# A graph network's edge sums in paired tiles, and its last normalization from the top node group down

### Which function is being tuned?

```python
dst = minimum((100000 * uniform(50000) ** 2.0).astype(int32), 99999)   # then sorted; src drawn evenly
...
for W, b in ((W0, b0), (W1, b1), (W2, b2)):            # three edge convolutions
    feat = concatenate([x[dst], x[src] - x[dst]], -1)
    agg = segment_max(relu(feat @ W + b), dst, n)
    x = concatenate([x, where(isfinite(agg), agg, 0.0)], -1)
x = x.reshape(n, 64, 4).max(-1)
...
y = layernorm(x + above)                               # "y1" in the kernel
agg = segment_sum(edge_weight[:, None] * y[dst], src, n)
o = agg @ weight + bias
o = o / maximum(norm(o), 1e-12)
out = layernorm(y + o)
```

### What does the change do?

Both tiles of a pair (0 and 1, 2 and 3) now go to one table: tiles 0 and 1 to the first, 2 and 3 to the second. The matrix of equal sources has three 128x128 blocks for each pair, so that an edge of the pair's first tile is also summed with the second tile's, and a repeat anywhere in the pair goes to a dummy row. An add waits only for the pair of the chunk before on its table. The scaled `y1` rows are made on ScalarE, four activations per chunk, and not on VectorE. The scatters are one stream of 392 in the order in which the chunks are made, 12 ahead of the first add, one per chunk between the adds and the rest in the last stage. The last stage takes the node groups from the top down; the table tiles (four deep) come free after the sum, the rows of `y1` (six deep) after the store, and the scratch tiles have buffers of their own.

```diff
-Y_EARLY = 1
+Y_FILL = TPC * Z_LATE
...
-        eq = [carve(CH) for _ in range(2)]
+        eq = [carve(6 * P).rearrange("p (k b f) -> p k b f", k=2, b=3) for _ in range(2)]
         sr = [carve(CH) for _ in range(4)]
-        eqm = carve(CH)
+        eqm = carve(6 * P).rearrange("p (k b f) -> p k b f", k=2, b=3)
...
-        F_DEEP = 5
+        F_DEEP, A_DEEP = 6, 4
         place[0] = 0
-        grp = [[carve(NPP * F), carve(NPP * G), carve(NPP * G)] for _ in range(F_DEEP)]
+        f_agg = [[carve(NPP * G) for _ in range(2)] for _ in range(A_DEEP)]
+        f_row = [carve(NPP * F) for _ in range(F_DEEP)]
+        f_s1 = [carve(NPP * G) for _ in range(2)]
+        f_s2 = carve(NPP * F)
...
             return RP if isinstance(n, int) and n == NG else P
+
+        def parts_f(n):
+            return parts_of(NG - n)
...
-                u = n % F_DEEP
-                if n >= F_DEEP:
-                    sp.wait_ge(f_out[u], 16 * (n // F_DEEP))
+                a = n % A_DEEP
+                if n >= A_DEEP:
+                    sp.wait_ge(f_sum, n - A_DEEP + 1)
+                    sp.wait_ge(f_mean, 2 * (n - A_DEEP) + 1)
                 for q in range(2):
-                    sp.dma_start(grp[u][1 + q][0:parts_of(n), :], group(agg_d[q], n)).then_inc(f_in[u], 16)
+                    sp.dma_start(f_agg[a][q][0:parts_f(n), :], group(agg_d[q], NG - n)).then_inc(f_in[a], 16)
...
-                rows_in = [sp.value_load(need_i[0:1, q * (NG + 1) + n:q * (NG + 1) + n + 1],
-                                         min_val=16 * uses(q) * Y_EARLY + 16 * (TPC - Y_EARLY),
-                                         max_val=16 * TPC * uses(q)) for q in range(4)]
+                rows_in = [sp.value_load(need_i[0:1, q * (NG + 1) + NG - n:q * (NG + 1) + NG - n + 1],
+                                         min_val=16 * TPC, max_val=16 * TPC * uses(q)) for q in range(4)]
                 for q in range(4):
                     sp.wait_ge(q3["d_y"][q], rows_in[q])
                     sp.nop(nofuse=True)
                 u = n % F_DEEP
-                sp.dma_start(grp[u][0][0:parts_of(n), :], group(y1_d, n)).then_inc(f_yin[u], 16)
+                if n >= F_DEEP:
+                    sp.wait_ge(f_out[u], 16 * (n // F_DEEP))
+                sp.dma_start(f_row[u][0:parts_f(n), :], group(y1_d, NG - n)).then_inc(f_yin[u], 16)
...
             def add(m, j):
-                if m > 0 or j >= 2:
-                    gp.wait_ge(q3["d_add"][j % 2], 16 * (2 * m + j // 2))
-                gp.indirect_dma_start(agg_d[j % 2][:, :], bass.IndirectOffsetOnAxis(ap=add_i[m % 4][:, j:j + 1], axis=0),
-                                      ga[m % 4][:, j * G:(j + 1) * G], None, compute_op=ALU.add).then_inc(q3["d_add"][j % 2], 16)
-
-            def scatter(chunk, j, done):
+                if m > 0 and j % 2 == 0:
+                    gp.wait_ge(q3["d_add"][j // 2], 32 * m)
+                gp.indirect_dma_start(agg_d[j // 2][:, :], bass.IndirectOffsetOnAxis(ap=add_i[m % 4][:, j:j + 1], axis=0),
+                                      ga[m % 4][:, j * G:(j + 1) * G], None, compute_op=ALU.add).then_inc(q3["d_add"][j // 2], 16)
+
+            def scatter(at):
+
+                i, j = at // TPC, at % TPC
+                chunk = at_chunk(3, i)
+                if j == 0:
+                    gp.wait_ge(q3["ys_ready"], i + 1)
+                    if i >= 4:
+                        gp.wait_ge(q3["d_y"][i % 4], 16 * TPC * (i // 4))
                 gp.indirect_dma_start(y1_d[:, :], index(dst_s, 0, chunk, j), xl[:, (chunk * TPC + j) * F:(chunk * TPC + j + 1) * F],
-                                      None, bounds_check=N - 1, oob_is_err=False).then_inc(done, 16)
-
-            for n in range(NCH + Z_LATE):
-                m = n - Z_LATE
-                if m >= 0:
-                    gp.wait_ge(q3["ga_ready"], m + 1)
-                    gp.wait_ge(q3["add_i"], m + 1)
-                    add(m, 0)
-                    add(m, 1)
-                if n < NCH:
-                    gp.wait_ge(q3["y_ready"], 3 * n + 3)
-                    for j in range(Y_EARLY):
-                        scatter(at_chunk(3, n), j, q3["d_y"][at_chunk(3, n) % 4])
-                if m >= 0:
-                    add(m, 2)
-                    add(m, 3)
+                                      None, bounds_check=N - 1, oob_is_err=False).then_inc(q3["d_y"][i % 4], 16)
+
+            for at in range(Y_FILL):
+                scatter(at)
+            for m in range(NCH):
+                gp.wait_ge(q3["ga_ready"], m + 1)
+                gp.wait_ge(q3["add_i"], m + 1)
+                add(m, 0)
+                add(m, 1)
+                scatter(Y_FILL + m)
+                add(m, 2)
+                add(m, 3)
             gp.nop(nofuse=True).then_inc(phase_done, 1)
 
 
-            for chunk in range(NCH):
-                gp.wait_ge(q3["d_y"][chunk % 4], 16 * Y_EARLY * uses(chunk % 4) + 16 * (TPC - Y_EARLY) * (chunk // 4))
-                for j in range(Y_EARLY, TPC):
-                    scatter(chunk, j, q3["d_y"][chunk % 4])
+            for at in range(Y_FILL + NCH, NT):
+                scatter(at)
...
+            def rows3(n, k, u):
+                w = u % 2
+                act.wait_ge(q3["y_ready"], 2 * n + 1)
+                act.nop(nofuse=True)
+                for j in range(TPC):
+                    ins = act.activation(xl_at(3, n)[:, j, :], yy[u][:, j * F:(j + 1) * F], ACT.Copy,
+                                         scale=st3[w][:, 3 * TPC + j:3 * TPC + j + 1])
+                ins.then_inc(q3["ys_ready"], 1)
+
+            stepped(act, [(fill3, 0), (project3, 2), (sum3, 4), (square3, 1), (root3, 1), (rows3, 2)], NCH, 4)
...
 
 
             def square1_f(n):
-                u, m = n % F_DEEP, parts_of(n)
+                u, m = n % F_DEEP, parts_f(n)
                 act.wait_ge(f_sum, n + 1)
-                act.activation(byf(grp[u][1], G)[0:m, :, 0:F], f_psum[n % 4][0:m], ACT.Square).then_inc(f_sq1, 1)
+                if n >= 2:
+                    act.wait_ge(f_nrm, n - 1)
+                act.activation(byf(f_s1[n % 2], G)[0:m, :, 0:F], f_psum[n % 4][0:m], ACT.Square).then_inc(f_sq1, 1)
...
             def square2_f(n):
-                u, m = n % F_DEEP, parts_of(n)
+                u, m = n % F_DEEP, parts_f(n)
                 act.wait_ge(f_h, n + 1)
-                act.activation(byf(grp[u][2][:, 0:NPP * F])[0:m], f_psum[n % 4][0:m], ACT.Square).then_inc(f_sq2, 1)
+                if n >= 1:
+                    act.wait_ge(f_var, n)
+                act.activation(byf(f_s2)[0:m], f_psum[n % 4][0:m], ACT.Square).then_inc(f_sq2, 1)
...
-                act.dma_start(group(out, n), grp[u][0][0:parts_of(n), :]).then_inc(f_out[u], 16)
+                act.dma_start(group(out, NG - n), f_row[u][0:parts_f(n), :]).then_inc(f_out[u], 16)
...
                 pe.nop(nofuse=True)
-                for j in range(TPC):
-                    last = nc.tensor.matmul(p_p[w][:, j * G:(j + 1) * G], eq[w][:, j * P:(j + 1) * P],
-                                            zs[w][:, j * G:(j + 1) * G], start=True, stop=True)
+                for k in range(2):
+                    a, b = zs[w][:, 2 * k * G:(2 * k + 1) * G], zs[w][:, (2 * k + 1) * G:(2 * k + 2) * G]
+                    out_a, out_b = p_p[w][:, 2 * k * G:(2 * k + 1) * G], p_p[w][:, (2 * k + 1) * G:(2 * k + 2) * G]
+                    nc.tensor.matmul(out_a, eq[w][:, k, 0, :], a, start=True, stop=False)
+                    nc.tensor.matmul(out_a, eq[w][:, k, 1, :], b, start=False, stop=True)
+                    last = nc.tensor.matmul(out_b, eq[w][:, k, 2, :], b, start=True, stop=True)
                 last.then_inc(q3["sum_ready"], 1)
...
-                pe.wait_ge(f_in[u], 32 * (n // F_DEEP) + 32)
+                a, m = n % A_DEEP, parts_f(n)
+                pe.wait_ge(f_in[a], 32 * (n // A_DEEP) + 32)
...
-                                                byf(grp[u][1 + q], G)[0:m, at:at + NPP // 2, 0:F], start=q == 0, stop=q == 1)
+                                                byf(f_agg[a][q], G)[0:m, at:at + NPP // 2, 0:F], start=q == 0, stop=q == 1)
...
-            v.tensor_scalar(n_first[0:NCH, :], n_first[0:NCH, :], n_firstd, None, ALU.is_gt).then_inc(n_made, 1)
+            link(v.tensor_scalar(n_slotf, n_slotf, 0.0, 16.0 * TPC, ALU.is_equal, ALU.mult), c_v)
+            v.tensor_scalar(n_first[0:NCH, :], n_first[0:NCH, :], n_lastd, None, ALU.is_le).then_inc(n_made, 1)
             ve.wait_ge(n_made, 2)
-            for q in range(4):
-                v.tensor_scalar(need_i[:, q * (NG + 1):(q + 1) * (NG + 1)], psum[0:1, 2, q * (NG + 1):(q + 1) * (NG + 1)],
-                                16.0 * (TPC - Y_EARLY), 16.0 * Y_EARLY * uses(q), ALU.max, ALU.add)
+            v.tensor_scalar(need_i[:, :], psum[0:1, 2, 0:4 * (NG + 1)], 16.0 * TPC, None, ALU.max)
...
-                eq3 = byf(eq[w], P)
```

(89 more changed lines are left out.)

2 lines of the change are left out of this document (removed).

### What does the profiler show before the change?

One profiled execution on the slowest core, in us unless ns is written; L12 is line 12 of the kernel. 1 busy time (PEld: TensorE's weight loads), 2 busy tenths in 40 slices (PEclk: granted clock), 3 DMA queues, 4 the chain that ended last, 5 costly groups with the idle time before them and its releaser, 6 DMA issues.

```text
span 3579.3 us, 46411 instructions
## 1 busy us (share of the span) xinstructions
PE 2099.6 (59%) x7496; PEld 1075.4 (30%) x7496; DVE 2322.7 (65%) x4600; ACT 904.3 (25%) x1814; POOL 2513.7 (70%) x2369
## 2 busy tenths in 40 slices
PE   4980005777767777778899855444444443146663
PEld 1220002222223333333233255444444443012221
DVE  5991006777657777767778777666666663058886
ACT  0002304555543333321111122222222221012222
POOL 5777766777757777767777657777777777777720
PEclk9995557888878888867766755555555555567886
DMA  4629925666657888867777744444444443158874
GB/s 167 217 74 316 356 82 153 180 188 185 184 159 205 211 212 211 209 170 217 211 207 210 201 92 77 69 69 69 69 69 68 68 68 30 53 194 271 283 272 160
DMA packets 547314, 581.86 MB, mean 163 GB/s; under 512 B 332692, under 2 KB 351039, under 8 KB 547246
## 3 DMA queue, kind: packets, MB, share of 16 engines
q1 hardware_dynamic: 215530, 247.18, 23.5%
q10 hardware_dynamic: 212548, 260.06, 21.4%
q0 software_dynamic: 119168, 73.96, 15.4%
HBM read 336.87 MB, written 235.06 MB: 160 GB/s over the span
## 4 chain that ended last, share of the span: by engine, by line
POOL 50%; issue 22%; DMA 12%; PE 10%; DVE 4%; ACT 1%; SPq 1%; POOLq 1%; ACTq 0%; DVEq 0%
POOL work L531 30%; POOL agg L574 15%; POOL y_d L578 5%; DMA work<-agg 2%; PE psum L1080 2%; DMA out_dram<-work 2%; DMA work<-xpos,src_g 2%; PE psum L1015 2%; PE psum L1014 2%; PE psum L1003 1%; DMA work<-table,first_g 1%; DMA work<-table,last_g 1%; PE psum L976 1%; DVE work L1265 1%; DMA work<-in_x_dram 1%
## 5 line engine op out<-in xcount | busy, mean ns | idle before, releaser
L1265 DVE TENSOR_TENSOR_SCAN work<-work,psum 64x512 f32<-64x512 f32 x582 | 728.2, 1265 | 166.4 <-PE psum L1015 115.9
L574 POOL DMA_INDIRECT agg<-work x392 | 627.7, 1601 | 208.9 <-issue 102.4
L976 PE MATMUL psum<-ident,work 64*128 64x64 f32 x1960 | 243.1, 265 | 460.9 <-DVE work L1265 457.8
L578 POOL DMA_INDIRECT y_d<-xl,dst_s x392 | 391.1, 998 | 153.0 <-issue 114.7
L531 POOL DMA_INDIRECT work<-in_x_dram,dst_g x392 | 379.4, 968 | 143.2 <-issue 118.8
L531 POOL DMA_INDIRECT work<-table,last_g x392 | 370.0, 944 | 139.2 <-issue 115.2
L531 POOL DMA_INDIRECT work<-xpos,src_g x392 | 370.0, 944 | 134.3 <-issue 112.4
L531 POOL DMA_INDIRECT work<-table,first_g x392 | 370.0, 944 | 133.8 <-issue 115.5
L1080 PE MATMUL psum<-work,ident 128*128 128x512 f32 (+1 forms) x392 | 251.8, 802 | 291.8 <-DMA work<-agg 269.6
L976 PEld LDWEIGHTS psum<-ident,work 64*128 64x128 f32 x1960 | 183.9, 166 | 778.4 <-issue 778.4
L960 PE MATMUL psum<-ident,work 128*128 128x128 f32 x392 | 73.0, 317 | 402.0 <-ACT work L721 303.8
(11 more groups left out here) (155 smaller groups left out, 3531.6 us busy)
## 6 DMA issues: line engine op xcount, KB each, us to landing
work<-same_d SPq DMA_DIRECT2D x392, 128.0 KB, 3.3
work<-agg SPq DMA_DIRECT2D x96, 520.0 KB, 4.7
work<-in_x_dram ACTq DMA_DIRECT2D x72, 512.0 KB, 5.5
agg<-fill ACTq DMA_DIRECT2D x49, 520.0 KB
agg<-fill ACTq DMA_DIRECT2D x98, 260.0 KB
xpos<-work ACTq DMA_DIRECT2D x48, 528.0 KB, 5.0
part_d<-work ACTq DMA_DIRECT2D x98, 256.0 KB
table<-work ACTq DMA_DIRECT2D x196, 128.0 KB
```

The costliest lines, as they stand in the source:

```text
L574: gp.indirect_dma_start(agg_d[j % 2][:, :], bass.IndirectOffsetOnAxis(ap=add_i[m % 4][:, j:j + 1], axis=0), ga[m % 4][:, j * G:(j + 1) * G ...
L578: gp.indirect_dma_start(y1_d[:, :], index(dst_s, 0, chunk, j), xl[:, (chunk * TPC + j) * F:(chunk * TPC + j + 1) * F], None, bounds_check= ...
L976: last = nc.tensor.transpose(bank[:, j * F:(j + 1) * F], rows_t[0:F, j * P:(j + 1) * P], ident[0:F, 0:F])
L1265: v.tensor_tensor_scan(back(out_[0:F, :], l), back(flags[0:F, :], l), back(data[0:F, :], l), start, ALU.add, ALU.max).then_inc(done, 1)
```

### How long did it take before?

| what | value |
|---|---|
| time, median of 3 runs | 3586.29 us (3569.23 to 3588.35) |
| the profiled execution's own time | 3581.06 us |
| its span | 3579.3 us |
| TensorE, VectorE, ScalarE, GpSimd busy | 59%, 65%, 25%, 70% of the span |
| chain that ended last, by engine | GpSimd 50%, issue 22%, DMA 12%, TensorE 10%, VectorE 4% |
| chain, GpSimd's lines | gathers (L531) 30%, adds to the tables (L574) 15%, scatters to `y1` (L578) 5% |

### What was predicted before the run?

GpSimd was taken to pace the edge-sum stage, and group work or the remaining scatters the last stage; 3586 less 90 us and 140 us gave 3356, predicted as 3355 us, range 3290 to 3430.

### What happened to the run time?

The kernel now needs 5.1% less time.

The changed kernel took 3402.64 us (median of 4 runs, 3396.77 to 3403.66) against 3583.81 us before (4 runs): a ratio of 0.949, 95% interval 0.947 to 0.951, 181 us less. The forecast was 3355 us, 3290 to 3430.

A forecast was written before the change was run, and what follows sets the result against it.

The forecast's parts named there:

- 90 us forecast: Edge-sum stage: saving counted from GpSimd's add waits going, at most 115 us, with VectorE's wider masks mostly absorbed.
- 110 scatters already made: Start of the last stage: these scatters cover nearly half the groups from the top down, leaving 282.
- these waits go, the add's 1.6 us and the issue gaps stay: Edge-sum stage, GpSimd: waits for an earlier add to land, 1.18 us per chunk, vanish; the rest of the add's time remains.
- bound of 115 us: Edge-sum stage: the most that removing GpSimd's waits for landed adds could save over 98 chunks.
- VectorE's longer work: Edge-sum stage: wider masks, 1.4 us more per chunk less 0.4 us for scaling, mostly absorbed by 2.4 us of waiting.
- 1.4 us more per chunk: Edge-sum stage, VectorE: estimated cost of wider masks, three operations of about 0.69 us becoming seven.
- The rival that these masks would make VectorE the limit at 12.5 us per chunk: Edge-sum stage: 245 us more, last stage saving only 105, giving 3726 us; slower by over 0.5% had chance 0.03.
- the credit given to moving the scaling: Edge-sum stage: 0.4 us per chunk off VectorE because ScalarE takes the scaling.
- 390 us forecast: Last stage: ends after some 390 us against 529 before, 140 us saved.
- work starts at once: Last stage: from the top down, groups need not wait at the start because scatters already made cover nearly half of them.
- 370 us of group work after a short start: Last stage: 50 groups at about 7.4 us each take 370 us.
- 364 us of scatters with group 0 some 20 us behind: Last stage: the 282 scatters left, 1.29 us each with gaps, take 364 us; group 0 follows by about 20 us.

### Why the forecast's direction and range held, and why 48 us were missing

**The main cause.** The kernel became 181 us faster (3583.81 to 3402.64) for two reasons. The larger is the order of the last stage: taken from the top, where few edges end, the node groups find their rows already scattered. In the full groups VectorE had waited 134.4 us for loads of `y1` rows, and the queue that issues these loads 155.1 us for scatters; after the change VectorE waits for none of them. The stage shrank from 533.0 to 419.7 us after the last add; with the new order but the old buffers, whose table loads wait for a store, it was 445.3 us, so order and scatter stream together made 88 us of the 113. The other is that an add of one pair no longer waits for the last one to land: with the old order of adds put back alone, the kernel took 3452.66 us, 50 more.

**The edge-sum stage: 90 us forecast, 66 measured.** The forecast took away GpSimd's waits for landed adds and left the rest of its work. The waits did go: the idle time before adds fell by 89.4 us (208.9 to 119.5), and what is left is the 0.3 us gap before each of the 392 adds. What was forgotten is that the change also puts work into this stage: the forecast credited the last stage with 110 scatters already made, where 98 had been, but charged nobody for the 12 more. Twelve scatters of 1.29 us now stand ahead of the first add in place of three, and it starts 52.0 us after the last gather of the pass before, in place of 41.4. Between the first and the last add the scatters, 98 in place of 95, take 8 us more with their gaps. That is some 19 of the 24 us that are missing. With no scatters ahead the first add starts 42.4 us after the last gather and the kernel took 3382.54 us, 20 less. The start is half of these 20 us; the other half are adds of over 1.6 us, of which that run has 37 and the changed kernel 52. They mostly run beside VectorE's mask multiplication, but that this is the cause was not tried. It was the step "these waits go, the add's 1.6 us and the issue gaps stay" that lacked a term.

That the forecast of 90 us lies so near the 89.4 is in part luck. Its bound of 115 us took the waits of 60 chunks, with the 0.3 us gap in each of them, for all 98; beyond the gaps no more than 89 us were there to be saved. And the 25 us between that bound and 90, left for VectorE's longer work, were never paid, as the part on the masks below shows.

**The order of adds and the rest.** The split of the gain is less clean than forecast. Putting the old order back brings 53 of the 77 us that the stretch from first to last add had lost. The other 24 us come with something else in the change: with the same rule, GpSimd stood idle before the adds for 176.3 us in that run and 208.9 before. In the traces 62 of the 98 fourth adds of a chunk took over 1.6 us before, 5 in that run; a fourth add landed on average 4.39 us after its start before, 3.90 in that run, and the second add of the next chunk waits for it. Why it was shorter was not tried. With the new order of adds it makes no difference where the scaling is done (880.0 us for the stretch with the scaling on VectorE, 881.4 with it on ScalarE); with the old order that was not tried. The cause of the 24 us stays open.

**VectorE's larger masks: the size as forecast, the toll nothing.** They were estimated at 1.4 us more per chunk, mostly absorbed by its waits. They cost 3.45 - 2.06 = 1.39 us, all of it absorbed: GpSimd, which waits for no one between the adds now, sets a pace of about 9 us per chunk. There was room to spare: another 0.42 us per chunk on VectorE changed nothing (3393.52 us). The rival that these masks would make VectorE the limit at 12.5 us per chunk thus falls, and with it the credit given to moving the scaling.

**The last stage: 390 us forecast, 420 measured.** (The forecast counted from a mark 4 us later, so the miss is some 26 us.) The step that failed is "work starts at once". The top group is the short one, 106 partitions of 16 nodes, and its table loads need 22 us where 128 partitions need 5. With these loads cut into 96 and 10 partitions the stage took 399.7 us, so they made 20 us of the miss; the other 6 us were not traced. The sign was there before: in the chain of waits one table load near the end, at 3528.44 us, took 20.59 us, and the forecast read past it. While the short group's loads were under way, only 0.13 of the 16 DMA engines' time was busy (the column before the last), about two engines' worth:

```profile
3538.00:3546.00 8.00, 0.00 (x0) 0.00 (x0) 0.00 (x0) 0.00 (x0) 0.00 (x0) 0.50 0.13 52
```

The Trainium skill, page "DMA: Bandwidth & Descriptors", section "Why a DMA increments its semaphore by 16 and not by 1", says that a transfer runs on the largest number of engines, at most 16, that divides the slowest dimension of both its sides, which in these loads is the partition count. For 106 that would be 2 and for 96 and 10 it would be 16 and 10; the share of 0.13 and the 6.4 us of the cut loads agree with it.

**What ends the last stage.** The forecast had two bounds within a few us of each other, 370 us of group work after a short start, and 364 us of scatters with group 0 some 20 us behind. The scatters were right to a microsecond (last one issued at 3344.5 us, 364 after the last add began), but they do not bind: with 12 more of them the stage took 420.1 us against 419.7. VectorE's work on the groups does: it is busy 45.75 of 50 us, and TensorE waits 133.7 us for it. VectorE's last operation on a group comes every 7.54 to 7.74 us until the last two, which follow after 3.01 us each; it starts at 3036.35 us for the first group and at 3395.91 for the last. That is 360 us; of the other 60, 56 are the start, up to the first group's last operation, and 4 the tail.

### What carries over to other kernels?

When work is moved from one stage to another, charge it where it lands before crediting where it leaves. Here 12 scatters moved into a stage that GpSimd limits: without those ahead of its first add the kernel was 20 us faster, and the stage that they left, which GpSimd does not limit, was no longer with them back (420.1 against 419.7 us). When a consumer needs scattered rows in parts, take the parts first whose rows come from the fewest writes, and let the producer write in that order. Look at the odd-sized first or last piece by itself: here its load took four times a full one's, and an order that puts it at the start puts that wait ahead of everything.

### What did the runs show of the hardware?

A load of 430.6 KB on 106 partitions was slower than one of 520 KB on 128: about 20 us against 5 at the end of the kernel before, 22 us for two at the start of the last stage after, and 6.4 us for both once cut into 96 and 10 partitions. At the end of the kernel before, the 16 DMA engines moved 52 GB/s at a busy share of 0.13 while the short group's loads were under way, against 282 GB/s at 0.82 in full flow. It also holds the issuing queue: 7.16 us for four issues, two of them of the short group, against 1.81 for four of full groups in the kernel before and 2.38 for six with the short group's cut, so the loads behind it are late too.

GpSimd needs 1.55 us (the median) to issue an indirect add of 128 rows of 65 floats and 0.98 us for a plain scatter of 128 rows of 64, each with a fixed gap of 0.3 us. An add lands about 3.2 us after its issue starts, up to 5.4. With only one other add between, as for the first two of the four adds of a chunk before the change, it often had not landed yet: 85 times the wait before an add ended with a landing.

The longer adds mostly ran beside VectorE's mask multiplication. Before the change 72 of the 392 adds took over 1.6 us, and they overlapped it for 0.67 us on average; the other 320 overlapped it for 0.04 us. After it, with 52 such adds, it was 0.61 and 0.12 us. An overlap alone does not make an add long: with the old order of adds put back, a fourth add of a chunk overlapped it for 0.47 us on average, and 5 of the 98 took over 1.6 us.
